# Attention outputs stored without a transpose, and a causal mask written into the score accumulators by ScalarE

**Profile.** One profiled execution on the slowest core, in us unless ns is written; L12 is line 12 of the kernel. 1 busy time (PEld: TensorE's weight loads), 2 busy tenths in 40 slices (PEclk: granted clock), 3 DMA queues, 4 the chain that ended last, 5 costly groups with the idle time before them and its releaser, 6 DMA issues. The chain is left out here.

```text
span 946.7 us, 14608 instructions
## 1 busy us (share of the span) xinstructions
PE 713.8 (75%) x4933; PEld 545.6 (58%) x4933; DVE 556.8 (59%) x1971; ACT 334.9 (35%) x589; POOL 185.9 (20%) x184
## 2 busy tenths in 40 slices
PE   4569898898989989998948788888731299999300
PEld 3437576575767657675526666666621278888300
DVE  5366666666766776667317676777649922222265
ACT  4105344343444434435623323222145433333113
POOL 2000110001012233332011010101012332231384
PEclk9789899998999999899969999999955599999755
DMA  6657566764568665544061131111035355555476
GB/s 221 134 117 157 145 146 173 172 138 139 138 164 181 131 126 108 112 83 59 25 227 63 67 93 63 45 45 44 21 136 161 105 159 167 164 166 146 123 243 210
DMA packets 68986, 121.14 MB, mean 128 GB/s; under 512 B 14067, under 2 KB 37363, under 8 KB 65843
## 3 DMA queue, kind: packets, MB, share of 16 engines
q1 hardware_dynamic: 56323, 101.08, 39.5%
q0 software_dynamic: 10288, 18.75, 8.5%
q10 hardware_dynamic: 2304, 0.40, 0.3%
HBM read 75.66 MB, written 44.04 MB: 126 GB/s over the span
## 5 line engine op out<-in xcount | busy, mean ns | idle before, releaser
L468 DVE CUSTOM_DVE_ANT_0 masked<-ps_s,mask 128x256 bf16<-128x256 f32 (+1 forms) x512 | 172.0, 386 | 131.8 <-PE ps_s L590 125.6
L404 ACT ACTIVATE probs<-ps_e 128x512 f32<-128x512 f32 (+1 forms) x256 | 125.3, 543 | 102.2 <-PE ps_e L616 87.9
L590 PE MATMUL ps_s<-k_st,q_st 96*128 96x256 bf16 (+1 forms) x512 | 88.3, 271 | 36.1 <-DVE n_max L468 26.3
L609 PE MATMUL ps_e<-q_st,k_st 99*128 99x256 bf16 (+1 forms) x512 | 93.9, 265 | 1.4 <-DMA q_st<-m_part 1.0
L1276 DVE TENSOR_TENSOR l_lo<-ps_x,l_hi 128x512 fp32r<-128x512 f32 x39 | 27.0, 691 | 98.4 <-ACT l_hi L1177 98.4
L345 POOL DMA_INDIRECT s_dram<-e_value,e_index x32 | 50.8, 1588 | 119.0 <-DMA s_dram<-e_value,e_index 106.5
L590 PEld LDWEIGHTS ps_s<-k_st,q_st 96*128 96x128 bf16 x512 | 35.9, 100 | 60.8 <-DVE n_max L468 37.9
L609 PEld LDWEIGHTS ps_e<-q_st,k_st 99*128 99x128 bf16 x512 | 48.7, 100 | 28.5 <-issue 5.7
L652 PE MATMUL ps_o<-probs,v_sb 128*17 128x256 f32 (+1 forms) x1024 | 59.9, 378 | 0.3 <-ACT probs L404 0.3
L1142 POOL DMA_INDIRECT xg<-x_dram,pair_token x39 | 38.8, 995 | 90.2 <-PE ps_x L1328 76.0
L577 PE MATMUL ps_g<-x_hi,w_hi 128*128 128x512 f32 x128 | 41.7, 452 | 15.9 <-ACT x_hi L370 11.5
(11 more groups left out here) (224 smaller groups left out, 1486.9 us busy)
## 6 DMA issues: line engine op xcount, KB each, us to landing
parts_dram<-parts SPq DMA_DIRECT2D x32, 384.0 KB, 2.6
y_dram<-s_raw SPq DMA_DIRECT2D x39, 256.0 KB, 2.0
s_dram<-x_raw SPq DMA_DIRECT2D x16, 512.0 KB, 4.8
s_raw<-s_dram SPq DMA_DIRECT2D x16, 512.0 KB, 4.1
k_st<-parts_dram SPq DMA_DIRECT2D x16, 384.0 KB, 5.8
q_st<-parts_dram SPq DMA_DIRECT2D x16, 384.0 KB, 7.4
x_raw<-in_x_t SPq DMA_DIRECT2D x4, 1024.0 KB, 12.0
k_st<-parts_dram SPq DMA_DIRECT2D x16, 256.0 KB, 7.8
```

The costliest lines, as they stand in the source:

```text
L404: act.activation(probs[:, head % SLOTS, c0:c1], ps_e[e % 3][:, 0:c1 - c0], ACT.Exp).then_inc(exp_done, 1)
L468: last = dve.tensor_tensor_reduce(out=masked[:, s % 2, n * width:(n + 1) * width], in0=ps_s[s % 2][:, n * width:(n + 1) * width], in1=mask ...
L590: mm = pe.matmul(ps[:, n * width:(n + 1) * width], q_st[0:ROWS, r % STACKS, h, i * P:(i + 1) * P], k_st[0:ROWS, r % STACKS, h, (i + 1) * P ...
L609: mm = pe.matmul(ps_e[e % 3][:, c0:c0 + width], k_st[0:MROWS, r % STACKS, h, j * P:(j + 1) * P], q_st[0:MROWS, r % STACKS, h, j * P:j * P ...
```

**Old kernel.**

| what | value |
|---|---|
| time, median of 3 runs | 948.78 us (946.24 to 951.04) |
| the profiled execution | 949.55 us, span 946.7 us |
| TensorE busy (PE) | 713.8 us (75%) |
| VectorE busy (DVE) | 556.8 us (59%) |
| ScalarE busy (ACT) | 334.9 us (35%) |
| GpSimd busy (POOL) | 185.9 us (20%) |
| moved by DMA | 121.14 MB, mean 128 GB/s |
| second part begins | about 480 us |

**Computes.**

```python
# x: [4, 512, 512]; 32 heads of 16; window 128
q = heads(x @ Wq.T); k = heads(x @ Wk.T); v = heads(x @ Wv.T)
scores = jnp.einsum('bhnrd,bhncd->bhnrc', qb, kw) * scale
dist = bs + r - c
valid = (dist >= 0) & (dist <= window) & (key_global >= 0)
scores = jnp.where(valid[None, None], scores, jnp.finfo(scores.dtype).min)
probs = jax.nn.softmax(scores, axis=-1)
out = jnp.einsum('bhnrc,bhncd->bhnrd', probs, vw)
return out @ Wo.T                       # _L0_attn_ref
...
x = _layernorm(x + _L0_attn_ref(x, Wq, Wk, Wv, Wo))
x = _layernorm(x + _L0_xattn_ref(x, ctx_1024, ...))   # energy softmax over features, x @ map
x = _layernorm(x + _L0_ffn_ref(x, ...))
```

**Modification.** TensorE writes the masks once into the three banks, and later products accumulate on what a bank holds. After each exponential, ScalarE copies the mask (bf16, 512 or 384 columns) from SBUF into the bank of the exponential before, for the half-head two further on; the score products wait for that copy. The copy of `ps_o` is stored as it is, [heads x 32, tokens], denominators in row 16 of each head. Once per batch the denominators are loaded, inverted by VectorE and stored in DRAM. The second part loads outputs and inverses, the latter repeated over 16 partitions, and VectorE multiplies them in SBUF; the transposes of both parts go. A few semaphores are merged, which changes no order.

```diff
         for g in range(GROUPS):
-            at += [(t + 4 * g + 5.6, "pv", r, g), (t + 4 * g + 7.75, "o_t", r, g)]
+            at += [(t + 4 * g + 5.6, "pv", r, g), (t + 4 * g + 7.0, "o_out", r, g)]
...
+    for b in range(B - 1):
+        t = HR * PER_BATCH * (b + 1)
+        at += [(t + 5.5, "den_in", b), (t + 6.5, "den_inv", b), (t + 7.5, "den_out", b)]
...
+        def seed(eng, head, half):
+
+            e, width = 2 * head + half, COLS - T if half else T
+            eng.wait_ge(exp_done, e - 2)
+            out, src = ps_e[e % 3][:, 0:width], mask_s[:].rearrange("p a w q -> p (a w q)")[:, 0:width]
+            eng.activation(out, src, ACT.Copy).then_inc(seeded[half], 1)
...
-                if kind == "o_t" and step[2] == GROUPS - 1:
-                    sp.wait_ge(norm_done, GROUPS * (r + 1))
-                    sp.dma_start(o_dram[r // PER_BATCH, :, (r % PER_BATCH) * FR:(r % PER_BATCH + 1) * FR].rearrange("(i p) f -> p i f", p=P),
-                                 o_n[:, r % 2]).then_inc(o_stored[r % 2], 16)
+                if kind == "o_out":
+
+                    g = GROUPS * r + step[2]
+                    sp.wait_ge(o_copied, g + 1)
+                    h = (HR * r + 4 * step[2]) % HEADS
+                    sp.dma_start(o_dram[r // PER_BATCH, h:h + 4].rearrange("h d t -> (h d) t"), o_sb[:, g % 2]).then_inc(o_stored[g % 2], 16)
+                if kind == "den_in":
+
+                    for i in range(2):
+                        sp.wait_ge(o_stored[i], 16 * GROUPS * PER_BATCH * (r + 1) // 2)
+                    if r:
+                        sp.wait_ge(den_moved, 16 * 2 * r)
+                    sp.dma_start(den[:], o_dram[r, :, DK].rearrange("h (c t) -> h c t", t=P)).then_inc(den_moved, 16)
+                if kind == "den_out":
+                    sp.wait_ge(den_inv, r + 1)
+                    sp.dma_start(rden_dram[r].rearrange("h (c t) -> (h c) t", t=P), den[:]).then_inc(den_moved, 16)
...
+            pool.tensor_copy(mask_s[:], mask_e[:].unsqueeze(1).broadcast_to([P, 2, 2, P])).then_inc(const_done, 1)
...
                         act.activation(probs[:, head % SLOTS, c0:c1], ps_e[e % 3][:, 0:c1 - c0], ACT.Exp).then_inc(exp_done, 1)
+                        if e >= 1 and e + 2 < 2 * B * HEADS:
+                            seed(act, (e + 2) // 2, half)
...
                     act.wait_ge(pv_done, g + 1)
-                    if g >= 1:
-                        wait_full(act, ("o_t", (g - 1) // GROUPS, (g - 1) % GROUPS))
-                    act.activation(o_sb[:], ps_o[:], ACT.Copy).then_inc(o_copied, 1)
+                    if g >= 2:
+                        act.wait_ge(o_stored[g % 2], 16 * (g // 2))
+                    act.activation(o_sb[:, g % 2], ps_o[:], ACT.Copy).then_inc(o_copied, 1)
...
+                if kind == "den_inv":
+                    dve.wait_ge(den_moved, 16 * (2 * r + 1))
+                    dve.reciprocal(den[:], den[:]).then_inc(den_inv, 1)
...
-                if kind == "o_t":
-
-                    g = GROUPS * r + step[2]
-                    ps, (bank, nth) = wait_full(dve, step), bank_of[step]
-                    heads = ps[:].rearrange("p (i h c) -> p i h c", i=TILES, h=4)
-                    dve.reciprocal(r_den[:, g % 2], heads[:, :, :, DK]).then_inc(den_done, 1)
-                    if r >= 2 and step[2] == 0:
-                        dve.wait_ge(o_stored[r % 2], 16 * (r // 2))
-                    dve.wait_ge(den_done, g + 1)
-                    for i in range(TILES):
-                        last = dve.tensor_tensor(
-                            o_n[:, r % 2, i, step[2] * 64:(step[2] + 1) * 64].rearrange("p (h d) -> p h d", h=4),
-                            heads[:, i, :, 0:DK], r_den[:, g % 2, i].unsqueeze(2).broadcast_to([P, 4, DK]), ALU.mult)
-                        if i == TILES - 1:
-                            last.then_inc(norm_done, 1)
-                    dve.wait_ge(norm_done, g + 1)
-                    dve.sem_inc(g_free[bank], 1)
...
+            for i in range(3):
+                pe.matmul(ps_e[i][:], id_b[:], mask_s[:].rearrange("p a w q -> p (a w q)"), start=True, stop=True)
...
                     for half in range(2):
                         e = 2 * (HR * r + h) + half
                         if e >= 3:
-                            pe.wait_ge(exp_done, e - 2)
+                            pe.wait_ge(seeded[half], (e - 2 + half) // 2)
                         for j in (2 * half, 2 * half + 1):
                             c0, width = 2 * P * (j % 2), min(2 * P, T - j * P)
                             mm = pe.matmul(ps_e[e % 3][:, c0:c0 + width], k_st[0:MROWS, r % STACKS, h, j * P:(j + 1) * P],
-                                           q_st[0:MROWS, r % STACKS, h, j * P:j * P + width], start=j % 2 == 0, stop=False,
+                                           q_st[0:MROWS, r % STACKS, h, j * P:j * P + width], start=False, stop=j % 2 == 1,
                                            skip_group_check=True)
-                        c1 = c0 + width
-                        right = mask_e[:].rearrange("p w q -> p (w q)")
-                        if c1 == T:
-                            right = right.unsqueeze(1).broadcast_to([P, 2, 2 * P])
-                            mm = pe.matmul(ps_e[e % 3][:].rearrange("p (a w) -> p a w", a=2), id_b[:], right, start=False, stop=True, skip_group_check=True)
-                        else:
-                            for a0, width in ((0, 2 * P), (2 * P, P)):
-                                mm = pe.matmul(ps_e[e % 3][:, a0:a0 + width], id_b[:], right[:, 0:width], start=False,
-                                               stop=True, skip_group_check=True)
                         mm.then_inc(e_full, 1)
...
-                if kind == "o_t":
-                    g = GROUPS * r + step[2]
-                    ps, full = take_bank(step)
-                    pe.wait_ge(o_copied, g + 1)
-                    for i in range(TILES):
-                        mm = pe.transpose(ps[:, i * P:(i + 1) * P], o_sb[:, i * P:(i + 1) * P], c.id_f[:])
-                    mm.then_inc(full, 1)
...
+            def load_o(b):
+
+                per = HEADS // KC
+                for k in range(KC):
+                    heads = o_dram[b, k * per:(k + 1) * per]
+                    sp.dma_start(on_sb[:, b % 2, k], heads[:, 0:DK]).then_inc(on_in[b % 2], 16)
+                    sp.dma_start(den_sb[:, b % 2, k], rden_dram[b, k * per:(k + 1) * per].unsqueeze(1).broadcast_to([per, DK, T])
+                                 ).then_inc(on_in[b % 2], 16)
...
             sp.dma_start(c_raw[:], ctx_t[0].rearrange("(k p) t -> p k t", p=P)).then_inc(c_in, 16)
 
+            load_o(0)
             sp.dma_start(x_sb[:, 1], wo_t.rearrange("(k p) n -> p k n", p=P)).then_inc(wo_in, 16)
             sp.dma_start(x_sb[:, 0], x[0].rearrange("(i p) f -> p i f", p=P)).then_inc(x_in[0], 16)
-            sp.dma_start(on_sb[:, 1], o_dram[1].rearrange("(i p) f -> p i f", p=P)).then_inc(on_in[1], 16)
+            sp.dma_start(den[:], o_dram[B - 1, :, DK].rearrange("h (c t) -> h c t", t=P)).then_inc(den_moved, 16)
+            load_o(1)
+            sp.wait_ge(den_inv, 1)
+            sp.dma_start(rden_dram[B - 1].rearrange("h (c t) -> (h c) t", t=P), den[:]).then_inc(den_moved, 16)
...
                 if kind in ("o_t", "x1_t", "x2_t"):
                     n, k = turn_no[step[:2]], step[2]
-                    act.wait_ge(full[bank], nth + 1)
+                    if kind == "o_t":
+                        act.wait_ge(div_done, b + 1)
+                    else:
+                        act.wait_ge(full[bank], nth + 1)
                     if n >= 2 and k == 0:
                         of, ob = turns[n - 2]
                         ub, un = bank_of[{"o_t": ("o_proj", ob, TILES - 1), "x1_t": ("mix", ob, TILES - 1), "x2_t": ("logit", ob)}[of]]
                         act.wait_ge(full[ub], un + 1)
-                    act.activation(t_hi[:, n % 2, k], ps[bank][:], ACT.Copy).then_inc(t_hi_done, 1)
+                    src = on_sb[:, b % 2, k] if kind == "o_t" else ps[bank][:]
+                    act.activation(t_hi[:, n % 2, k], src, ACT.Copy).then_inc(t_hi_done, 1)
...
+            def divide(b):
+
+                dve.wait_ge(on_in[b % 2], 16 * 2 * KC * (b // 2 + 1))
+                dve.tensor_tensor(on_sb[:, b % 2], on_sb[:, b % 2], den_sb[:, b % 2], ALU.mult).then_inc(div_done, 1)
...
+                if step == ("o_t", 0, 0):
+                    divide(0)
+                if kind == "a_t" and b and step[2] == 0:
+                    divide(b)
+                if step == ("kx", 0):
+                    dve.wait_ge(den_moved, 16)
+                    dve.reciprocal(den[:], den[:]).then_inc(den_inv, 1)
...
-                        elif kind == "o_t":
-                            pe.wait_ge(on_in[b % 2], 16 * (b // 2 + 1))
...
-    o_dram = dram("o_dram", [B, T, D], F32)
+    o_dram = dram("o_dram", [B, HEADS, P // 4, T], F32)
```

(77 more changed lines are left out.)

41 lines of the change are left out of this document (21 added, 20 removed).

**After the run.** The edit cost 6.5% of the run time.

The changed kernel takes 1009.0 us (median of 4 runs, 1007.2 to 1014.8) against 948.3 us: a ratio of 1.065, 95% interval 1.060 to 1.070. It is 60.7 us slower, where 32 us faster was forecast. The profiled execution has a span of 1008.1 us.

The account below looks back on a forecast made before the run. TensorE, busy 91 us of every 100, was taken to bound the attention part; 74 us gross less 18 (copies), 20 (maxima) and 3 (second part) leaves 33 us, so 916 us, range 892 to 944 us.

Parts of the forecast that it names:

- outputs stored without a transpose (inverses late): Attention part, TensorE: output transposes removed save about 0.45 us a group, 14 us, plus the 10 us TensorE waited ahead of them.
- mask by ScalarE's copies in place of TensorE's products: Attention part: removed mask products save about 0.39 us a head, 50 us for 128 heads; waiting for ScalarE's copies returns 18.
- TensorE waits longer for VectorE's maxima: Attention part: VectorE's unchanged maxima, already holding TensorE up for 15 us, do so more often, costing about 20 us.
- second part: load, multiply and order: Second part: loses 7 us of transposes and a 9.3 us wait, but starts behind a 2 MB load and multiply; 3 us net loss.
- 74 us gross from TensorE's stream: Attention part: mask products 50 us, output transposes 14 us and the 10 us wait ahead of them, all taken as saved.
- 15 to 20 us on heads without a projection: Attention part: heads taking only 1.0 to 2.7 us, where TensorE waits for the copy that follows the previous exponential.
- The way named as the strongest to the other side: Most heads: two exponentials and two copies form the longest loop, 3.3 us; 0.1 us more a head gives 965 us; slower 0.10.

**Why the prediction was wrong.**

The forecast was 916 us, 32 us less than before; the kernel takes 1009 us, 61 us more. The runs give the sum step by step, in us, each the difference of two profiled executions:

| step | forecast | measured |
|---|---|---|
| outputs stored without a transpose (inverses late) | -24 | -9 |
| VectorE waits for the denominators three times | 0 | +19 |
| mask by ScalarE's copies in place of TensorE's products | -50 and +18 | +27 |
| TensorE waits longer for VectorE's maxima | +20 | in the rows above |
| second part: load, multiply and order | +3 | +24 |
| sum | -33 | +61 |

The timed ratios say the same: 1.015 with mask products and late inverses, 1.034 with the inverses early, 1.065 with the copies as well, each within 0.008.

- **The main cause is ScalarE's copies of the mask (the seeds), 27 of the 61 us.** With TensorE's mask products put back in place of ScalarE's copies, and all else as changed, the attention part ended at 490.2 us and not 517.2 us; with the copies alone put into the kernel before it ended at 514.3 us and not 480.0 us. Each copy takes ScalarE 554 ns, and it stands between two exponentials in one engine's order, while TensorE waits for it with the next head's scores (37 us in 72 waits). ScalarE went from 41 to 59 us busy in 100.

- **The step that failed first: 74 us gross from TensorE's stream.** The prediction took the 50 us that the mask products occupy as time won, because TensorE was busy 91 us of 100. With no mask at all, neither products nor copies, the attention part was 18.5 us shorter than with the products. TensorE's waits for VectorE's maxima grew from 54.6 to 67.9 us in all, and its granted clock was a little lower (0.86 to 0.90 from 100 to 400 us, against 0.88 to 0.93). The last 16 heads won nothing: 24.0 us at 0.86 without a mask, 22.2 us at 1.00 with the products. With the copies in place the products were worth nothing either: with both the second part began at 517.4 us, with the copies alone at 517.2 us.

- **The price of the copies was too low, though the mechanism was named.** The prediction put 15 to 20 us on heads without a projection, in which TensorE would wait for the copy. Against the mask-free kernel the copies cost 45 us (471.7 to 517.2). It reasoned from the mean, 2.4 us of ScalarE in 3.2 us a head. At the end of the part no projections are left and hardly any maxima: the last 16 heads take 22.2 us with products and 38.1 us with copies, 2.4 us a head. From the first to the last exponential of the last 28 heads it is 56.4 and 75.8 us, so 19 of the 27 us between copies and products are lost there. The way named as the strongest to the other side, exponential and copy as the longest loop, was right there, but it was given 0.1 us a head over all heads, and 965 us.

- **The clock was taken as given.** The durations came from rows with a granted clock of 0.95 to 0.97. With the copies it was 0.81 to 0.85 from 200 to 400 us and 0.66 at the end, a mean between its two levels of 0.50 and 1.00. Where mask products ran beside the copies the clock at the end was 1.00, and the last 16 heads took 33.1 us in place of 38.1 us. So the clock is a part of it, about 5 us there, and follows from a TensorE that waits. "The Trainium skill", page "TensorE: Matmul & The Clock Gate", section "What's actually happening", says that the throttled state is the default and that activity releases it. By that the granted clock should fall in a TensorE that waits for ScalarE, and the trace agrees (0.66 with 48 products in 10 us, 1.00 with 87).

- **The round trip of the denominators was not priced at all.** The inverse stands one head behind the load in the order of steps, and the load lands about 9 us after its issue (issued at 316.3, used at 325.6 us); VectorE waits 19.5 us in three such places, and its maxima with it. Taken seven heads later, with nothing else moved, the attention part was 19 us shorter with mask products. With the copies, and with the second part's order changed too, it was 23 us shorter (517.2 to 493.8 us).

- **The second part was priced at 3 us and costs 24.** It takes 218 and 213 us in the two kernels with transposed outputs, and 242 to 250 us in the six without. By the starts in the two timelines 14 us are lost up to the second batch's map transposes: 9 us ahead of the first output projection, by VectorE's 15.2 us wait for the outputs and repeated inverses, and 4 us where TensorE waits 6.6 us in place of 2.8 us for GpSimd's half of the second batch's context. Then 3 to 4 us are lost in each of three batches, where the multiply and the splits stand between the map's transposes and the output projection and TensorE waits 4.4 us, which the output transposes had filled. The lower clock after the wait costs more of this than the wait itself. Before, and after (start, us, engine, line, operation; then the granted clock of the stretch):

```profile
546.83 1.91 PE L1004 MATMUL ps_c<-id_f,on_sb 128*128 128x128 f32 x16
549.84 1.17 PE L1018 MATMUL ps_c<-wo_hi,t_hi 128*128 128x512 f32 x4 [1.11 <-DVE a_lo L917]
549.80:556.00 6.20, 4.55 (x19) 3.42 (x20) 4.88 (x9) 0.00 (x0) 0.00 (x0) 1.00 0.62 193
...
602.89 2.04 PE L1049 MATMUL ps_c<-wo_hi,t_hi 128*128 128x512 f32 x4 [4.42 <-issue]
602.90:609.00 6.10, 5.49 (x12) 3.90 (x13) 4.30 (x9) 0.00 (x0) 0.00 (x0) 0.50 0.52 178
```

The projection begins 1.6 us later behind the map's transposes, and itself takes 15.7 us in place of 13.2 us, because its first products run at the lower clock. Putting the multiply behind the first energies made the second part no shorter (246.5 us): TensorE then waited 21.1 us for the result of the same multiply. That these transposes were some 7 us of TensorE's work was about right, and beside the point: they ran while ScalarE and VectorE split the map, and with them in the gap the clock stayed at 1.00.

- **What was right.** Transposes out of the attention part are a gain, but of 9 us with the waits for the denominators away, where 24 us were forecast. TensorE does wait longer for VectorE's maxima: 35.7 us in that kernel against 26.3 us before.

What stays open is how the second part's 24 us divide between more data (130.0 MB moved in place of 121.1) and the order of steps; only one other order was run. What the mask products are worth with the inverses taken late was not measured either, nor at the clock of the kernel before; 18.5 us is their worth with early inverses.

**What to carry to other kernels.**

A busy share of 91% does not make an engine's removed work time won: look at what the next engine in the loop does in the stretches with the least other work, and take the sum there, not from the mean. Where the engine that frees an accumulator is the slowest of the loop, work moved onto it lengthens the loop by its whole duration, and the engine relieved then waits, at a lower clock. Before taking small work out of a gap of TensorE, look at the granted clock of what follows the gap: in the second part that cost more than the wait, though no run put filling work back there to test it. A load whose result an in-order engine needs at its next step is a wait of its full latency; put some heads between them.

**What the runs showed of the hardware.**

- A ScalarE copy of bf16 from SBUF into a PSUM accumulator lasts as long as an exponential out of it: 554 ns against 545 ns in the mean. Starts follow the copy of 512 columns by 0.52 us and that of 384 by 0.42 us, so a column is worth 0.8 ns. "The Trainium skill", page "PSUM — Partial Sum Buffer", section "Specifications (TRN2)", gives 0.83 ns an element for a ScalarE copy of 2-byte elements into PSUM; the trace's difference agrees, for bf16 read and float32 written.
- TensorE with about the same busy time in 10 us was granted 0.66 in one kernel (6.8 us, 48 products) and 1.00 in another (7.3 us, 87 products) at the same place. Four products of the output projection took 2.04 us at 0.50 and 1.17 us at 1.00. So a busy share read at the lower clock hides how little is done: look at the number of instructions as well.
- A load of 64 KB in 128 pieces of 512 bytes was used about 9 us after its issue, behind the stacks' loads on the same queue. The stores of the outputs on that queue, 256 KB each, took 7.9 us to land in the median of 32, where those of the kernel before took 2.5 us in the median of 16. Whether the queue or the form of the transfers makes this, no run separates.
- After a gap of 4.4 us TensorE was granted 0.50 for the next 6 us; where 16 transposes filled most of that gap, it was granted 1.00.
